# Cross-scan layers: turning the second scan order on GpSimd's and ScalarE's writes in place of TensorE's reads

## The diff under test

`u` and `read` of the second order are written so that the places lie in row order. In the turn that prepares a second order, TensorE computes `u` from `g_cm` without a stride, and ScalarE's copy out of PSUM writes it turned (the scan needs it in column order, and it does not change where it lies). In second-order turns GpSimd reads `state` and `c_rows` in order and writes `read` with a stride of 32 elements, so that TensorE reads it in order. The product of `u` with the skip weights is added in the first order's turn, behind tiles 2, 3 and 4, and no longer in the second's behind tiles 0, 1 and 2.

```diff
-CROSS_SKIP_AT = (0, 1, 2)
+CROSS_SKIP_AT = (2, 3, 4)
...
-            def g_half(image, order, i):
-                img = g_cm[:, bass.ts(image, L)]
-                if order == 0:
-                    return img[:, i * HALF:(i + 1) * HALF]
-                return img.rearrange("p (h w) -> p w h", w=W)[:, i * (W // 2):(i + 1) * (W // 2), :]
+            def g_half(image, i):
+                return g_cm[:, bass.ts(image, L)][:, i * HALF:(i + 1) * HALF]
...
-            def y_half(t, o, i):
-                src = read[:, t % READS, :] if isinstance(t, int) else t
-                if o == 0:
-                    return src[:, i * HALF:(i + 1) * HALF]
-                return src.rearrange("p (w h) -> p h w", h=H)[:, i * (H // 2):(i + 1) * (H // 2), :]
...
-                        m = nc.tensor.matmul(y_ps[i * BLK:(i + 1) * BLK, c, :], fold[:, :], y_half(t, o, i),
+                        m = nc.tensor.matmul(y_ps[i * BLK:(i + 1) * BLK, c, :], fold[:, :],
+                                             read[:, t % READS, i * HALF:(i + 1) * HALF],
                                              start=first, stop=last, skip_group_check=True)
                     m.then_inc(y_added, 1)
-                    if o == 1 and t in CROSS_SKIP_AT:
+                    if o == 0 and t in CROSS_SKIP_AT:
...
-                                             y_half(u[rows:rows + BLK, j, :], o, i), start=False, stop=False,
+                                             u[rows:rows + BLK, j, i * HALF:(i + 1) * HALF], start=False, stop=False,
...
-                    ins = nc.scalar.copy(u[:, j, s], side_ps[:, :])
+                    if turn.next_order == 0:
+                        ins = nc.scalar.copy(u[:, j, s], side_ps[:, :])
+                    else:
+                        turned = u[:, j, :].rearrange("p (w h) -> p h w", h=H)[:, i * (H // 2):(i + 1) * (H // 2), :]
+                        ins = nc.scalar.copy(turned, side_ps[:, :].rearrange("p (h w) -> p h w", w=W))
...
-                    nc.gpsimd.tensor_tensor(read[:, t % READS, :], state[:, t % STATES, :], c_rows[:, g % 2, :],
-                                            ALU.mult).then_inc(multiplied, 1)
+                    to, by, row = read[:, t % READS, :], state[:, t % STATES, :], c_rows[:, g % 2, :]
+                    if turn.r == 1:
+                        to = to.rearrange("p (h w) -> p w h", w=W)
+                        by, row = (a.rearrange("p (w h) -> p w h", h=H) for a in (by, row))
+                    nc.gpsimd.tensor_tensor(to, by, row, ALU.mult).then_inc(multiplied, 1)
```

More of the change, by code:

```diff
@@ L609, in side @@
                 if kind == "u":
-                    parts = [(w_u[:, j * 128:(j + 1) * 128], g_half(turn.next_image, turn.next_order, i))]
+                    parts = [(w_u[:, j * 128:(j + 1) * 128], g_half(turn.next_image, i))]
                 elif kind == "bc":
@@ L621, in side @@
                 elif kind == "z":
-                    parts = [(w_z[:, j * 128:(j + 1) * 128], g_half(turn.done_image, 0, i))]
+                    parts = [(w_z[:, j * 128:(j + 1) * 128], g_half(turn.done_image, i))]
                 elif kind == "shift":
```

## The computation

```python
x_hw = xc.reshape(Bb, D_INNER, L)
x_wh = jnp.transpose(xc, (0, 1, 3, 2)).reshape(Bb, D_INNER, L)
x_hwwh = jnp.stack([x_hw, x_wh], axis=1)
xs = jnp.concatenate([x_hwwh, jnp.flip(x_hwwh, axis=-1)], axis=1)
...
h = dA * h + dBu                       # for each of L = 1024 places, 192 channels, 16 states
y = jnp.einsum('bkdn,bkn->bkd', h, ct)
...
return y + u * Ds[None, :, None]
...
wh_y = jnp.transpose(out_y[:, 1].reshape(Bb, D_INNER, W, H), (0, 1, 3, 2)).reshape(Bb, D_INNER, L)
y = out_y[:, 0] + inv_y[:, 0] + wh_y + invwh_y
```

## Baseline

| | before |
|---|---|
| time, median of 3 (lowest to highest) | 3590.24 us (3587.51 to 3597.89) |
| the profiled execution: time, span | 3596.97 us, 3595.1 us |
| granted TensorE clock, mean | 0.802 |
| busy: VectorE, GpSimd, TensorE, ScalarE | 83%, 79%, 76%, 56% |

### Profiler output for the unedited kernel

The page is one execution under the profiler, slowest core; times in us unless marked ns, Lnnn a source line. Parts: engine busy times, 40 slices in busy tenths (PEclk is TensorE's granted clock), DMA queues, the critical chain, the costliest instruction groups (busy, mean ns, idle before and its releaser), DMA issues. The chain is left out here.

```text
span 3595.1 us, 27498 instructions
## 1 busy us (share of the span) xinstructions
PE 2717.0 (76%) x5948; PEld 626.7 (17%) x5948; DVE 2981.3 (83%) x1934; ACT 2027.2 (56%) x2262; POOL 2825.5 (79%) x1212
## 2 busy tenths in 40 slices
PE   5669877887888698245667676778878886988787
PEld 2111111111111111111111112111111111111111
DVE  1899899899989897675988932998999898989994
ACT  3566565657565664313655524656665656656563
POOL 0899999999999997003666613999999999989994
PEclk9778887888788777667789778879887887878787
DMA  2655656473755554103443403574637555555643
GB/s 48 163 136 139 143 137 156 124 169 100 175 137 141 136 144 111 30 0 89 124 107 83 118 1 85 138 172 123 162 107 169 135 138 137 138 138 135 160 121 96
DMA packets 140881, 437.19 MB, mean 122 GB/s; under 512 B 33909, under 2 KB 34619, under 8 KB 140395
## 3 DMA queue, kind: packets, MB, share of 16 engines
q1 hardware_dynamic: 140714, 435.58, 50.1%
HBM read 307.56 MB, written 6.82 MB: 87 GB/s over the span
## 5 line engine op out<-in xcount | busy, mean ns | idle before, releaser
L881 POOL TENSOR_TENSOR L_read<-L_state,L_c_rows 128x1024 f32<-128x1024 f32 x768 | 1799.6, 2363 | 103.2 <-DVE L_state L989 90.0
L671 PE MATMUL L_y_ps<-L_read,L_fold 128*64 128x512 f32 x3072 | 1230.1, 905 | 312.1 <-POOL L_read L881 311.2
L868 POOL TENSOR_TENSOR L_state<-L_du,L_b_rows 128x1024 f32<-128x1024 f32 x256 | 605.3, 2364 | 26.6 <-POOL L_read L881 3.9
L989 DVE TENSOR_TENSOR_SCAN L_state<-L_decay,L_work_ps 128x1024 f32<-128x1024 f32 x256 | 585.3, 2286 | 26.7 <-DVE L_work_ps L970 2.5
L989 DVE TENSOR_TENSOR_SCAN L_state<-L_work_ps,L_state 128x1024 f32<-128x1024 f32 x256 | 581.2, 2270 | 29.8 <-POOL L_state L868 21.3
L814 ACT ACTIVATE L_work_ps<-L_delta,L_a_neg 128x1024 f32<-128x1024 f32 x256 | 286.3, 1118 | 562.4 <-DVE L_state L989 562.3
L989 DVE TENSOR_TENSOR_SCAN L_state<-L_decay,L_row_ps 128x1024 f32<-128x1024 f32 x256 | 585.4, 2287 | 8.8
L814 ACT ACTIVATE L_decay<-L_delta,L_a_neg 128x1024 f32<-128x1024 f32 x512 | 584.3, 1141 | 12.9 <-DVE L_state L989 6.1
L970 DVE TENSOR_TENSOR L_work_ps<-L_du,L_row_ps 128x1024 f32<-128x1024 f32 x256 | 314.3, 1228 | 214.4 <-issue 147.0
L671 PEld LDWEIGHTS L_y_ps<-L_read,L_fold 128*64 128x64 f32 x3072 | 191.2, 157 | 1190.1 <-POOL L_read L881 747.1
L1519 POOL TENSOR_TENSOR L_read<-L_state,L_c_rows 128x1024 f32<-128x1024 f32 x96 | 237.1, 2470 | 165.7 <-DVE L_state L1625 139.5
(11 more groups left out here) (323 smaller groups left out, 2897.7 us busy)
## 6 DMA issues: line engine op xcount, KB each, us to landing
L_b_rows<-L_bc_dram SPq DMA_DIRECT2D x580, 256.0 KB, 4.2
L_c_rows<-L_bc_dram SPq DMA_DIRECT2D x580, 256.0 KB, 4.0
L_delta<-L_delta SPq DMA_DIRECT2D x204, 256.0 KB, 5.9
L_du<-L_du SPq DMA_DIRECT2D x140, 256.0 KB, 6.2
L_du<-L_u SPq DMA_DIRECT2D x64, 256.0 KB, 6.0
L_bc_dram<-L_dbl SPq DMA_DIRECT2D x40, 128.0 KB, 3.4
L_delta<-L_delta_a SPq DMA_DIRECT2D x16, 256.0 KB, 4.4
L_du<-L_du_a SPq DMA_DIRECT2D x16, 256.0 KB, 5.1
```

The costliest lines, as they stand in the source:

```text
L671: m = nc.tensor.matmul(y_ps[i * BLK:(i + 1) * BLK, c, :], fold[:, :], y_half(t, o, i), start=first, stop=last, skip_group_check=True)
L868: nc.gpsimd.tensor_tensor(state[:, last, :], du2[:, d * NBLK + last, :], b_rows[:, g % 2, :], ALU.mult).then_inc(injected_c, 1)
L881: nc.gpsimd.tensor_tensor(read[:, t % READS, :], state[:, t % STATES, :], c_rows[:, g % 2, :], ALU.mult).then_inc(multiplied, 1)
L989: nc.vector.tensor_tensor_scan(state[:, c, way], by[:, way], fed[:, way], 0.0, ALU.mult, ALU.add).then_inc(scanned, 1)
```

## A guess before measuring

GpSimd was taken to set the pace, VectorE close behind. Of 13.0 us of products' waits for TensorE and a few us of late side matmuls, 15 us were counted as gain, nothing for skips or ScalarE: 3575 us, range 3553 to 3630.

## On the chip

The kernel needs nearly the same time, 0.48% less.

| | before | after |
|---|---|---|
| time, median (lowest to highest) | 3588.41 us (3577.24 to 3597.89), 10 runs | 3567.04 us (3563.33 to 3572.94), 10 runs |
| ratio of the times | | 0.9952, 95% interval 0.9941 to 0.9963 |
| the profiled execution: time, span | 3596.97 us, 3595.1 us | 3564.30 us, 3562.5 us |
| TensorE busy | 2717.0 us, 76% | 2456.9 us, 69% |
| VectorE, GpSimd, ScalarE busy | 83%, 79%, 56% | 84%, 79%, 57% |

The kernel is faster by half a per cent: 21 us by the medians, 17 us by the ratio, which is not the quotient of the two medians. The two profiled executions are 33 us apart, more than the medians: the one before lies near the slowest of its runs, the one after near the fastest. So the traces are used for where the time went, and the medians and the ratio for how much.

A forecast was written before the change was run, and what follows sets the result against it.

The forecast's parts named there:

- What bounds the turn: Second-order turn: GpSimd sets the pace, busy 149.80 of 160 us, with VectorE at 144.34 and TensorE at 143.04.
- The strided write on GpSimd keeps the product at 2.36 us: GpSimd's second-order product, taken as held by reading and computing, keeps 2.36 us while writing at a stride; no row shows it.
- the rival of a tenth more: Strided write slows GpSimd's 384 products by a tenth: 91 us on the path, about 3680 us; slower by over 0.3%: 0.23.
- TensorE's saving lies nearly all off the path: Second-order adding matmuls fall from 1037 towards 643 ns: about 38 us a turn, 300 in all, nearly all off the path.
- What comes back, 15 us by fewer waits for TensorE: Second-order turns: 15 us counted, from products' 13.0 us of waits for adding matmuls and a few us of late side matmuls.
- late side matmuls that hold VectorE: Where late side matmuls hold VectorE and so the scans, a few us can come back.
- Nothing counted for the skips: Skip matmuls, 1076 ns each, move to the first order's start and should become shorter; nothing counted.
- ScalarE's turned copies cost nothing: ScalarE's turned copies: nothing counted, as ScalarE is busy only 102.50 of 160 us in a second-order turn.

## Afterwards

### Why the prediction was right on the time and wrong on the place

The main cause of the measured 0.5% is the move of the six skip matmuls of an image (`u` times the skip weights) away from the start of the second-order turn. With that move alone the kernel took 3568.6 us against 3586.0, ratio 0.9957; with the whole change 3567.0, ratio 0.9952. With the whole change but the skips left where they were it took 3578.0, ratio 0.9981. With the skips left out of the kernel before, it took 3570.3 us, ratio 0.9962. That the move is the cause is shown by these runs; the way it acts is seen in the traces for 1.7 of the 3.1 us that a second-order turn gains, and open for the rest.

- **What bounds the turn: right.** GpSimd was taken to set the pace with VectorE close behind. In a second-order stretch it is busy 150.58 of 157 us after the change, and it was 149.80 of 160 before.
- **The strided write on GpSimd keeps the product at 2.36 us: right.** This was the step on which the forecast stood, argued without a row. The write cost 13 ns a product on average, 5 us over 384, and the rival of a tenth more, with 91 us, did not come. The reason given was that reading and computing hold the product, and not writing. With the stride on the inputs the product took 3692 ns and the kernel 4023.8 us, so a stride counts on the side that is read; reading and computing were not told apart. The Trainium skill, "GPSIMD Engine Reference", section "Performance pitfalls for Q7 kernels", puts an SBUF read with a step over 8 bytes at about half as much again per element. The trace agrees for this built-in product and steps of 128 bytes: 3692 over 2378 ns is 1.55.
- **TensorE's saving lies nearly all off the path: right, its size too large.** The forecast took 1037 and 643 ns, which are times of single records, for times of whole matmuls; the records overlap (two make a matmul). It came to 38 us a turn and 300 us in all for the adding matmuls, which fold `read` into `y_ps`. Their busy time fell by 203 us, from 1230.1 to 1026.7, and TensorE's in all by 260, from 2717.0 to 2456.9. With its strided reads of the products put back and the rest kept, the kernel took 3570.4 us, ratio 0.9961 with an interval of 0.9947 to 0.9975, which holds the 0.9952 of the change.
- **What comes back, 15 us by fewer waits for TensorE: the size is near by luck, the cause is not the one named.** GpSimd's waits for the adding matmuls did fall, from 13.0 to 2.7 us, and its waits for the scans by 19 us more. But the forecast put this down to shorter adding matmuls, and the kernel in which only the skips moved has nearly the same: 3.6 us of waits for them. At the start of the turn, where the waits stood, the granted clock was 0.50, TensorE's 1.2 GHz level, and there a tile's matmuls take 1.97 to 1.98 us with or without the stride. Reading in order could not empty that queue; taking 6 us of skips out of it could. The forecast also named late side matmuls that hold VectorE, at a few us: that way is real, and the skips were what made them late.
- **Nothing counted for the skips: wrong, the step that failed.** The forecast gave them 1076 ns each and counted nothing for their move, as it took TensorE to have room in each tile (in a second-order turn it was busy 143 of 160 us). The question was where they stand: in the fourth turn TensorE was busy 19.00 of 19.00 us from the first skip on, through most of the matmuls for `u`, against 16.16 after. The way to the path leads through order as much as through the engine: ScalarE takes `u` from PSUM, and its copy of the B row stands behind that, so VectorE waited 2.07 us for that copy, though the row's transfer had been issued 12 us before the copy began, and such transfers take 5.6 us at the median. Over the kernel these waits of VectorE fell from 58.0 to 39.5 us, and to 44.6 with only the skips moved. Leaving the skips out altogether gains no more than moving them (0.9962 against 0.9957), so their new place costs nothing that shows.
- **ScalarE's turned copies cost nothing: right.** They take 1042 ns each in place of 585, and with straight copies and TensorE's strided reads for `u` put back the kernel took 3567.9 us, no difference.

The low clock is part of the cause, as far as the traces tell. The skips held up the start only where TensorE stayed at 1.2 GHz until 23 us or more behind the turn's first product: the tenth product then came at 30.3 to 30.6 us in seven of the eight turns before. In the one turn whose clock rose at 17.7 us it came at 28.6 us with the skips in place; the kernel after has 28.4 to 28.7 us in all eight turns, in seven of which the clock rose and stayed up only from 23 us on.

Three things stay open. The 1.4 us of a turn's gain that come behind the thirty-first product came with the skips moved alone too, but no run shows by what. The kernel with the skips at their old place still gained 0.2%; in seven of its eight second-order turns the clock rose 17 to 18 us behind the first product, no run holds the clock fixed, and so it is not known whether the reads in order had a part in that. And only about half of what that kernel lost against the whole change lies, in its one profiled execution, in the second-order turns.

### What to carry to other kernels

Cost a move of work by the stretch it leaves and the stretch it enters, at the clock granted there, and not by the engine's mean load: six matmuls an image, taken out of a stretch in which TensorE was busy 19 of 19 us at 1.2 GHz, were worth 0.4%, and some 200 us of shorter adding matmuls next to nothing. Where an engine that takes side results works in order, ask what of the main path stands behind them in its queue. If a layout has to be turned in GpSimd's product, turn it on the side that is written: that cost 13 ns of 2368 here, and turning the inputs some 1300.

### What the runs showed of the hardware

**TensorE loses the doubled clock to a strided read.** A tile's adding matmuls (four records) with a stride of 128 bytes between fp32 elements, kernel before, in a stretch granted 1.00:

```profile
648.95 1.92 PE L671 MATMUL L_y_ps<-L_read,L_fold 128*64 128x512 f32 x4
```

```profile
644.00:650.00 6.00, 6.00 (x15) 0.99 (x14) 5.81 (x5) 3.66 (x5) 5.92 (x4) 1.00 0.24 68
```

The same work in order, kernel after, also granted 1.00:

```profile
643.37 1.08 PE L662 MATMUL L_y_ps<-L_read,L_fold 128*64 128x512 f32 x4
```

```profile
643.00:649.00 6.00, 2.95 (x10) 0.69 (x10) 5.73 (x4) 5.83 (x7) 6.00 (x3) 1.00 0.70 175
```

At 2.4 GHz the stride takes 1.92 us in place of 1.08. At 1.2 GHz both take 1.97 to 1.98 us, in stretches granted 0.50 (605 to 624 us before, 602 to 621 us after).

**On GpSimd a stride has its price on the side that is read.** A strided output costs half a per cent (2368 to 2381 ns) and strided inputs 55% (3692 over 2378 ns). ScalarE's copy of 512 elements out of PSUM into a strided view takes 1042 ns instead of 585. The Trainium skill, "SBUF — State Buffer", section "Door 1: The DMA port swizzle", has SBUF lines of 16 bytes and a penalty for each access that goes to a new line. The trace agrees in part. TensorE's reads at its higher clock, ScalarE's writes and GpSimd's reads took longer with the stride; TensorE's reads at 1.2 GHz took no longer, and GpSimd's writes only 13 ns.
